# A linear-attention loop on one core: the next tile's cumulative sum, on 64x64 pieces, placed ahead of this tile's key turns, and the block products written to another bank

## The chip, the core and the metric

The kernel is one program on one core of one Trainium2 chip. The metric is the device time of one execution in microseconds (us), lower is better. The engines of the core are named as the profile names them: PE (TensorE matmuls, with PEld for its weight loads), DVE (VectorE), ACT (ScalarE), POOL (GpSimd) and SP (SyncE, which issues the DMAs). PSUM, into which PE writes, has eight banks, `bank[:, 0, :]` to `bank[:, 7, :]`, each 512 float32 wide.

## The reference: what is computed

Four residual layers run on x of shape (4, 256, 256): gated linear attention, a feed-forward with ternary weights, block attention, and the same feed-forward again. That makes 1024 tokens. Only the first layer's loop is touched. Its forward pass, cut to what matters, with 8 heads, 128 key and 32 value dimensions, chunks of 64 tokens and blocks of 16:

```
q, k, v = (hidden_states @ W for W in (Wq, Wk, Wv))
gk = log_sigmoid(hidden_states @ Wgk1 @ Wgk2 + bgk2) / 16
def step(S, inp):                       # one chunk of 64 tokens
    bq, bk, bv, bg = inp
    Bc = cumsum(bg, axis=1); Blast = Bc[:, -1]; eBlast = exp(Blast)
    q_exp = bq * eBlast[:, None]
    k_exp = bk * exp(Blast[:, None] - Bc)
    S_new = eBlast[..., None] * S + einsum('bchd,bche->bhde', k_exp, bv)
    O_inter = einsum('bchd,bhde->bche', q_exp, S_new)
    # in blocks of 16 tokens: sq, sk, sv, sb are bq, bk, bv, Bc cut up
    P = einsum('bjmhd,bjnhd->bjmnh', sq * exp(sb), sk * exp(-sb))
    colsum = tril(P).sum(axis=2)
    return S_new, O_inter + colsum * sv
x = o + hidden_states @ Wg              # then a norm per head, silu, @ Wo
```

## The kernel before, in words

The loop over `n` in `range(NT)` takes 8 tiles of 128 tokens (two chunks of 64 each). Every engine has its own program, written out by hand, and runs it strictly in the order in which it is written; semaphores (`wait_ge` and `then_inc`) tie the engines together. There is no scheduler.

What belongs to tile n, and which engine does it:

- PE `gate(n)` (L359, L362) makes the gate's logits in banks 0 and 1. ACT `magnitude` (L696) and `decay` (L702, L704) and DVE `log_gate` (L964) turn them into the log gates `gS`, signalled as `g_in`. The gates run one tile ahead: `gate(n+1)` stands at the head of iteration n.
- PE `cumsum(n)` (L371) multiplies `gS` by the 128x128 triangular constant, 8 products of 128x128, into banks 2 and 3, head by head. ACT then makes `eN` = exp(-sum) (L754) and `eB` = exp(sum) (L757).
- PE `project` (L379) makes keys and queries, transposed, in bank 4 (heads 0 to 3) and bank 5 (heads 4 to 7), 8 products of 128x128 for each half. DVE multiplies the keys by `eN` to `kk` (L1101). The queries of a half go into the same bank once `kk` of that half has been made.
- ACT copies the queries to `qS` (L768), DVE makes `qq` = `qS` times `eB` (L1120) and copies the last column of each chunk to `eL` (L1124).
- PE makes values and gate in bank 6 (L470), ACT copies them to `vbd` and `vgS` (L779, L782). PE turns `kk` (the key turns, L479) into banks 4 and 5, ACT copies them to `kkT` (L789); only then may the next tile's `project(n+1, Wk, 0)` write bank 4.
- PE's block products (L488), 32 products that each have 32 output partitions, go to bank 2, and DVE masks and sums them (L1132, L1136; `cs_in`).
- In iteration n+1, behind the first half of the keys, PE `add_keys(n)` (L404) puts `kkT` times `vbd` in bank 6; DVE `state(n)` (L1026 to L1030) updates the state; PE `read_state(n)` (L393) reads it into bank 7, between the two halves of the queries; DVE `add_state` (L981) and the norm follow, ACT's `gate_y` is the silu, and in iteration n+2 `turn_y(n)` (L412) and `project_y(n)` (L418) make the layer's output, in bank 7 too.

Beside this, the loop holds work for the next layer: ACT sums the absolute values of the raw feed-forward weights at the end of iteration 0 (L799, `summed`), PE adds them across partitions in iteration 1 (L453), and DVE quantises the weights after `state(n)`, in iterations 1 to 4, a part in each (`quantise(n - 1)`, L1057 and L1058; three large parts and a small one). Iterations 5 and 6 hold norm steps of the next layer on DVE. In iteration 0, `low_rank(2)` (L342) makes the second half of the low-rank gate input in bank 7, and DVE `stack_low(2)` (L1064 to L1068) splits it into `uS` (`us_in`).

PE's order in iteration n (n from 2 to 6) is: `gate(n+1)`, keys half 0, `add_keys(n-1)`, `cumsum(n)`, `turn_y(n-2)`, keys half 1, `project_y(n-2)`, queries half 0, `read_state(n-1)`, queries half 1, values and gate, key turns, block products.

Of the kernel before, what the change touches and what calls it, by code (L numbers as in the profile page):

```python
# [15 lines left out]
P = 128  # L16
# [12 lines left out]
PB = 2 * SC  # L29
GATE = 1.0 / 16.0  # L30
# [24 lines left out]
def build(nc, x, wq, wk, wv, wg, wgk1, wgk2, bgk2, wo, ln_w, ln_b, w1t, w2t, w3t,  # L55
          bwq, bwk, bwv, bwo, const_f, out):
    ctx = ExitStack()
    with ctx:
# [205 lines left out]
        LOW_PARTS = ((6, slice(0, P)), (7, slice(P, HT)), (7, slice(HT, NTOK)))  # L264
# [57 lines left out]
        def _(pe):  # L322
# [9 lines left out]
            def low_rank(i):  # L332

                b, tok = LOW_PARTS[i]
                pe.wait_ge(sems["xnT_in"], KC * (2 if i == 2 else 1))
                if i == 1:
                    pe.wait_ge(sems["wg1s_in"], 1)
                if i == 2:
                    pe.wait_ge(sems["us_in"], 1)
                for k in range(KC):  # L340
                    w = Wg1s[:, k, :, :].rearrange("p s r -> p (s r)") if i else Wg1[:, k, :]
                    last = nc.tensor.matmul(bank[0:GS if i else LOW, b, 0:tok.stop - tok.start], w, xnT[:, k, tok],  # L342
                                            start=(k == 0), stop=(k == KC - 1))
                last.then_inc(sems["u_ps"], 1)

            def gate(n):
                t = ORDER[n]
                if n < 2:
                    pe.wait_ge(sems["u_in"], n + 1)
                else:  # L350
                    pe.wait_ge(sems["us_in"], n // HTT + 1)
                    pe.wait_ge(sems["wg2s_in"], 1)
                    pe.wait_ge(padded, 4)
                if n:
                    pe.wait_ge(sems["g_in"], n)
                for j in range(2):
                    cols = slice(j * 512, (j + 1) * 512)
                    if n < 2:
                        last = nc.tensor.matmul(bank[:, j, :], uT[:, t * P:(t + 1) * P], Wg2[:, cols],  # L359
                                                start=True, stop=True)  # L360
                    else:
                        last = nc.tensor.matmul(bank[:, j, :], uS[:, t * P:(t + 1) * P], Wg2s[:, cols],  # L362
                                                start=True, stop=True)
                last.then_inc(sems["gk_ps"], 1)

            def cumsum(n):
                pe.wait_ge(sems["g_in"], n + 1)
                if n:
                    pe.wait_ge(sems["cs_in"], n)
                for h in range(H):  # L370
                    last = nc.tensor.matmul(bank[:, 2 + h // HH, (h % HH) * P:(h % HH + 1) * P],  # L371
                                            gS[:, h * DK:(h + 1) * DK], tril, start=True, stop=True)
                last.then_inc(sems["bt_ps"], 1)
# [10 lines left out]
            def read_state(n):  # L384
                pe.wait_ge(sems["es_in"], n + 1)
                if n:
# [3 lines left out]
                for h in range(H):  # L390
                    for i in range(P // PB):
                        tok = slice(i * PB, (i + 1) * PB)
                        last = nc.tensor.matmul(bank[tok, 7, h * DV:(h + 1) * DV], qS[:, h, tok],  # L393
                                                eS[:, h, i * PB // CH, :], start=True, stop=True)
                last.then_inc(sems["o_ps"], 1)

            def add_keys(n):
# [3 lines left out]
                for h in range(H):  # L401
                    for i in range(P // PB):
                        d = slice(i * PB, (i + 1) * PB)
# [33 lines left out]
            for n in range(NT):  # L437
# [5 lines left out]
                if n:  # L443
# [3 lines left out]
                    cumsum(n)  # L447
                if n == NT - 1:
                    turn(2, 0, 0, "xT_ps2")
                if n == 1:  # L450
                    pe.wait_ge(summed, len(raw_parts))
                    pe.wait_ge(sems["us_in"], 2)
                    nc.tensor.matmul(bank[:, 7, 0:4], ones[:, :], asum[:, :],  # L453
                                     start=True, stop=True).then_inc(totals, 1)
                if n >= 2:
                    turn_y(n - 2)
# [16 lines left out]
                if n == 0:  # L473
                    pe.wait_ge(sems["eb_in"], 1)
                    turn(1, 1, 2, "xnT_ps")
                for hb in range(2):
# [4 lines left out]
                if n == 0:  # L481
                    low_rank(2)
                pe.wait_ge(sems["qq_in"], 2 * n + 2)
                pe.wait_ge(sems["eb_in"], n + 1)
                for h in range(H):
                    for i in range(P // PB):
                        tok = slice(i * PB, (i + 1) * PB)
                        last = nc.tensor.matmul(bank[tok, 2, h * PB:(h + 1) * PB],  # L488
# [32 lines left out]
            pe.wait_ge(ternary, len(raw_parts))  # L521
            turn_y(NT - 2)
# [3 lines left out]
            pe.wait_ge(sems["cs_in"], NT)  # L526
# [151 lines left out]
        def _(act):  # L678
# [26 lines left out]

            def turned_y(n):
# [40 lines left out]
            for n in range(NT):  # L747
                if 0 < n < NT - 1:
                    magnitude(n + 1)
                act.wait_ge(sems["bt_ps"], n + 1)  # L750
                if n:
                    act.wait_ge(sems["eb_used"], n)
                cum = bank[:, 2:4, :].rearrange("p a (h t) -> p (a h) t", t=P)
                nc.scalar.activation(eN, cum, ACT.Exp, scale=-1.0).then_inc(sems["en_in"], 1)  # L754
                if n >= 2:
                    turned_y(n - 2)
                nc.scalar.activation(eB, cum, ACT.Exp).then_inc(sems["eb_in"], 1)  # L757
                if n == 0:
                    magnitude(1)
# [27 lines left out]
                for hb in range(2):  # L787
                    act.wait_ge(sems["tr_ps"], 2 * n + hb + 1)
                    nc.scalar.activation(kkT[:, hb * HH:(hb + 1) * HH, :].rearrange("p h t -> p (h t)"),  # L789
                                         bank[:, 4 + hb, :], ACT.Copy).then_inc(sems["kkT_in"], 1)  # L790
                if n:
                    gate_y(n - 1)
                if n == 0:
# [103 lines left out]
        def _(dve):  # L897
# [196 lines left out]
            for n in range(NT):  # L1094
# [37 lines left out]
                link(nc.vector.tensor_tensor(pm, bank[:, 2, 0:H * PB].rearrange("p (h t) -> p h t", t=PB),  # L1132
# [278 lines left out]
```

## Time and profile before

| | us |
|---|---|
| median of 3 runs (402.96, 404.92, 405.32) | 404.92 |
| the profiled execution, its device time | 403.09 |
| its span in the trace | 401.3 |
| busy: PE, PEld | 339.2, 217.7 |
| busy: DVE, ACT, POOL | 250.3, 175.8, 36.9 |

The page also shows the granted PE clock in 40 slices, in tenths of full speed: it is full (9) through the first 18 slices or so, in which the loop lies, and between 6 and 9 behind them. The loop runs from about 23 us to about 160 us of the span. In the rows below a first number is the start in us from the span's start, the second the duration in us; a bracket at a row's end is the idle time of the engine ahead of that row and what ended it.

### The profile page before, as it was taken

To read this page: it belongs to the slowest core of one execution; us is meant where nothing else is said; L and a number is where in the kernel's file an instruction comes from. 1 tells how busy PE (TensorE), PEld (TensorE's weight loads), DVE (VectorE), ACT (ScalarE), POOL (GpSimd) and SP (SyncE) were. 2 spreads that over 40 slices of the span, in tenths; PEclk is the share of its full clock that TensorE was granted. 3 is DMA by queue.
4 is the path that set the end of the run, shared out by engine and by line. 5 is a ranking of instruction groups with operands and counts; after the bars stand their busy time and mean duration, and the time that the engine had idled before them with its cause. 6 is when DMAs were issued, how large, how long until landed. Compare 5 with 4: busy or idle time off the path is not lost.

```text
span 401.3 us, 8395 instructions
## 1 busy us (share of the span) xinstructions
PE 339.2 (85%) x3426; PEld 217.7 (54%) x3426; DVE 250.3 (62%) x582; ACT 175.8 (44%) x322; POOL 36.9 (9%) x55
## 2 busy tenths in 40 slices
PE   1899999988999898767979388889499699977897
PEld 1386977868797687424445244455244332433444
DVE  6845767768576875697864744695346553169373
ACT  1448575746556464451352212136235343425260
POOL 3000310101001010300004422400000000000000
PEclk9999999999999999996999769899689886899699
DMA  7950000000000000000000000000000000000002
GB/s 240 317 202 2 2 4 0 3 2 2 3 2 3 2 2 2 3 0 0 1 2 0 1 2 0 1 2 3 1 2 2 1 1 2 0 0 2 26 2 78
DMA packets 8029, 9.23 MB, mean 23 GB/s; under 512 B 2180, under 2 KB 6852, under 8 KB 7992
## 3 DMA queue, kind: packets, MB, share of 16 engines
q1 hardware_dynamic: 7992, 8.71, 6.7%
q8 instruction: 27, 0.44, 0.4%
q14 instruction: 10, 0.08, 0.1%
HBM read 7.59 MB, written 1.05 MB: 22 GB/s over the span
## 4 chain that ended last, share of the span: by engine, by line
PE 54%; DVE 23%; SPq 9%; ACT 8%; issue 4%; DMA 1%; DVEq 0%; ACTq 0%
PE bank L379 11%; SPq L312 9%; PE bank L514 6%; PE bank L599 6%; PE bank L502 5%; PE bank L614 4%; PE bank L624 3%; PE bank L549 3%; PE bank L470 3%; PE bank L582 2%; DVE scratch L1151 2%; DVE region L1159 2%; PE bank L371 2%; PE bank L404 2%; DVE st L926 2%
## 5 line engine op out<-in xcount | busy, mean ns | idle before, releaser
L1227 DVE TENSOR_REDUCE nmx<-bank 128x4 f32<-128x1024 f32 x32 | 38.3, 1217 | 39.1 <-PE bank L582 38.7
L879 ACT ACTIVATE scratch<-bank 128x512 f32<-128x512 f32 x64 | 34.9, 596 | 49.7 <-PE bank L599 49.7
L599 PE MATMUL bank<-region 32*128 32x512 f32 x128 | 44.4, 706 | 7.4 <-DMA region<-nmT 4.5
L502 PE MATMUL bank<-xnT,W 128*128 128x512 f16 (+1 forms) x192 | 43.5, 380 | 2.0 <-DVE scratch L1151 1.9
L582 PE MATMUL bank<-region 32*128 32x256 f32 x256 | 32.9, 411 | 6.8 <-DVE nmx L1227 6.7
L379 PE MATMUL bank<-xnT,Wq 128*128 128x128 f32 x256 | 32.4, 280 | 4.5 <-DVE scratch L1101 4.5
L379 PEld LDWEIGHTS bank<-xnT,Wq 128*128 128x128 f32 x256 | 29.9, 192 | 7.4 <-DVE scratch L1101 7.0
L379 PE MATMUL bank<-xnT,Wk 128*128 128x128 f32 x256 | 32.4, 281 | 1.3 <-ACT scratch L789 1.3
L514 PE MATMUL bank<-W,region 128*128 128x256 f16 x192 | 28.9, 303 | 5.3 <-DVE region L1159 5.2
L379 PEld LDWEIGHTS bank<-xnT,Wk 128*128 128x128 f32 x256 | 30.8, 196 | 4.7 <-ACT scratch L789 3.9
L502 PEld LDWEIGHTS bank<-xnT,W 128*128 128x128 f16 (+1 forms) x192 | 18.4, 100 | 26.2 <-issue 8.2
L807 ACT ACTIVATE scratch<-bank 128x512 f32<-128x512 f32 (+1 forms) x24 | 14.3, 596 | 35.1 <-PE bank L502 33.9
L582 PEld LDWEIGHTS bank<-region 32*128 32x128 f32 x256 | 21.8, 194 | 14.1 <-DVE nmx L1227 10.0
L599 PEld LDWEIGHTS bank<-region 32*128 32x128 f32 x128 | 14.6, 204 | 26.2 <-ACT scratch L879 10.8
L514 PEld LDWEIGHTS bank<-W,region 128*128 128x128 f16 x192 | 17.8, 105 | 16.8 <-issue 11.5
L328 PE MATMUL bank<-cf,xn 128*128 128x128 f32 x64 | 10.7, 316 | 15.1 <-DVE xn L949 15.1
L1151 DVE SCALAR_TENSOR_TENSOR scratch<-bank,scratch 128x512 f32<-128x512 f32 (+1 forms) x24 | 16.5, 688 | 10.0 <-ACT scratch L807 9.8
L549 PE MATMUL bank<-Wqkv,xnT 128*128 128x512 f32 x32 | 20.5, 781 | 1.2 <-ACT xnT L682 1.2
L614 PE MATMUL bank<-scratch,vo 128*32 128x512 f32 x128 | 18.1, 691 | 2.3 <-DVE scratch L1241 2.3
L855 ACT ACTIVATE region<-bank 128x512 f32<-128x512 f32 x8 | 4.8, 597 | 34.7 <-PE bank L561 34.7
L1164 DVE SCALAR_TENSOR_TENSOR Xe<-bank,Xo 128x256 f32<-128x256 f32 x16 | 6.8, 423 | 19.1 <-PE bank L514 19.0
L1331 POOL TENSOR_TENSOR y<-vgS,cs 128x256 f32<-128x256 f32 x8 | 4.9, 618 | 145.2 <-DVE cs L1136 145.2
(142 smaller groups left out, 564.3 us busy)
## 6 DMA issues: line engine op xcount, KB each, us to landing
region<-nmT SPq DMA_DIRECT2D x128, 0.5 KB
Wk<-in_wk SPq DMA_DIRECT2D x1, 1024.0 KB, 6.8
Wq<-in_wq SPq DMA_DIRECT2D x1, 1024.0 KB, 6.8
out<-Xe SPq DMA_DIRECT2D x8, 128.0 KB, 1.7
region<-in_w1t SPq DMA_DIRECT2D x1, 704.0 KB, 8.3
region<-in_w2t SPq DMA_DIRECT2D x1, 704.0 KB, 9.5
region<-in_w3t SPq DMA_DIRECT2D x1, 640.0 KB, 9.7
Xe<-in_x SPq DMA_DIRECT2D x4, 128.0 KB, 2.1
```

The source lines that it names most:

```text
L312: sp.dma_start(qT[j * VT + HD:j * VT + HD + 1, :, t * P + k * 32:t * P + (k + 1) * 32], nmT[k * 32 + j * QB:k * 32 + (j + 1) * QB, t, :]). ...
L379: last = nc.tensor.matmul(bank[:, 4 + hb, (h % HH) * P:(h % HH + 1) * P], w[:, k, h * DK:(h + 1) * DK], xnT[:, k, t * P:(t + 1) * P], star ...
L502: last = nc.tensor.matmul(bank[0:r, up_bank(g) + j, :], w[:, k, m * P:m * P + r], xp[:, k, c * HT:(c + 1) * HT], start=(k == 0 and part == ...
L514: last = nc.tensor.matmul(bank[:, 6 + t % 2, 0:D], hp[0:r, m, t * P:(t + 1) * P], W3[0:r, m, :], start=(m == 0 and part == 0), stop=(m == ...
L549: last = nc.tensor.matmul(bank[:, 4 + t % 2, :], xnT[:, k, t * P:(t + 1) * P], Wqkv[:, k, :], start=(k == 0), stop=(k == KC - 1))
L582: last = nc.tensor.matmul(bank[:, 2 * (p % 2) + j % 2, i * T:(i + 1) * T], qT[rows, 2 * half + i, k0 + qt * P:k0 + (qt + 1) * P], kT[rows, ...
L599: nc.tensor.matmul(dst, kT[rows, half, k0 + kt * P:k0 + (kt + 1) * P], qT[rows, 2 * half:2 * half + 2, k0:k0 + T], start=True, stop=True). ...
L614: last = nc.tensor.matmul(bank[j * VT:(j + 1) * VT, 7, :], vo[:, b * TT + kt, 2 * j + hw, :], prob[:, (GROUP * w + 2 * kt + j // 2) % SLOT ...
L807: nc.scalar.activation(sg[0:r, g % 2, :], bank[0:r, up_bank(g), :], ACT.Sigmoid, scale=1.0 / XS).then_inc(sems[f"sig_in{s}"], 1)
L879: nc.scalar.activation(prob[:, u % SLOTS, i, :], bank[:, 4 + s % 3, :], ACT.Exp, scale=HD ** -0.5).then_inc(sems["prob_in"], 1)
L1151: nc.vector.scalar_tensor_tensor(out=hf[0:r, g % 2, :], in0=bank[0:r, up_bank(g) + 1, :], scalar=HS / XS, in1=sg[0:r, g % 2, :], op0=ALU.m ...
L1227: nc.vector.tensor_reduce(to[:, 2 * pair:2 * pair + 2, half, :], bank[:, b0:b0 + 2, :].rearrange("p j (i k) -> p j i k", i=2), AX_X, ALU.m ...
```

## The change

`cumsum(n+1)` stands in iteration n, behind values and gate and ahead of the key turns (in iteration 0: behind `low_rank(2)`, ahead of the block products); only `cumsum(0)` keeps its place. Each cumulative sum takes 32 products of 64x64 (two chunks of tokens by two halves of the key dimension, for 8 heads) instead of 8 of 128x128; the zero quarters of the triangle are left out, and chunk 0 lies in bank 2, chunk 1 in bank 3. ACT's `eN` and `eB` of tile n+1 (`falling`, `rising`) stand behind `kkT` of tile n, with `gate_y(n-1)` between them. The block products go to bank 7, with the waits that this needs: for `o_used` ahead of them, for `cs_in` ahead of `turn_y` and `read_state`. `add_keys` and `read_state` take 16 products with 64 output partitions instead of 32 with 32. `low_rank(2)` writes bank 0 instead of 7, and `gate(n)` for n of 2 and more waits for `us_in` 2.

```
-        LOW_PARTS = ((6, slice(0, P)), (7, slice(P, HT)), (7, slice(HT, NTOK)))
+        LOW_PARTS = ((6, slice(0, P)), (7, slice(P, HT)), (0, slice(HT, NTOK)))
...
                 if i == 2:
-                    pe.wait_ge(sems["us_in"], 1)
+                    pe.wait_ge(sems["g_in"], 2)
...
-                    pe.wait_ge(sems["us_in"], n // HTT + 1)
+                    pe.wait_ge(sems["us_in"], 2)
...
             def cumsum(n):
                 pe.wait_ge(sems["g_in"], n + 1)
                 if n:
-                    pe.wait_ge(sems["cs_in"], n)
+                    pe.wait_ge(sems["eb_in"], n)
+                if n == 1:
+                    pe.wait_ge(sems["xnT_in"], 2 * KC)
                 for h in range(H):
-                    last = nc.tensor.matmul(bank[:, 2 + h // HH, (h % HH) * P:(h % HH + 1) * P],
-                                            gS[:, h * DK:(h + 1) * DK], tril, start=True, stop=True)
+                    for c in range(2):
+                        tok = slice(c * CH, (c + 1) * CH)
+                        for d in range(0, DK, CB):
+                            last = nc.tensor.matmul(bank[d:d + CB, 2 + c, h * CH:(h + 1) * CH],
+                                                    gS[tok, h * DK + d:h * DK + d + CB], tril[tok, tok],
+                                                    start=True, stop=True)
...
             def read_state(n):
                 pe.wait_ge(sems["es_in"], n + 1)
+                pe.wait_ge(sems["cs_in"], n + 1)
...
-                    for i in range(P // PB):
-                        tok = slice(i * PB, (i + 1) * PB)
+                    for c in range(2):
+                        tok = slice(c * CH, (c + 1) * CH)
                         last = nc.tensor.matmul(bank[tok, 7, h * DV:(h + 1) * DV], qS[:, h, tok],
-                                                eS[:, h, i * PB // CH, :], start=True, stop=True)
+                                                eS[:, h, c, :], start=True, stop=True)
...
                     add_keys(n - 1)
-                    cumsum(n)
...
                 if n == 0:
                     pe.wait_ge(sems["eb_in"], 1)
                     turn(1, 1, 2, "xnT_ps")
+                elif n + 1 < NT:
+                    cumsum(n + 1)
...
                 if n == 0:
                     low_rank(2)
+                    cumsum(1)
                 pe.wait_ge(sems["qq_in"], 2 * n + 2)
+                if n:
+                    pe.wait_ge(sems["o_used"], n)
...
-                        last = nc.tensor.matmul(bank[tok, 2, h * PB:(h + 1) * PB],
+                        last = nc.tensor.matmul(bank[tok, 7, h * PB:(h + 1) * PB],
...
                                          bank[:, 4 + hb, :], ACT.Copy).then_inc(sems["kkT_in"], 1)
+                if n + 1 < NT:
+                    falling(n + 1)
                 if n:
                     gate_y(n - 1)
+                if n + 1 < NT:
+                    rising(n + 1)
```

The order of the instructions on PE, from the values and gate of one middle iteration to the second half of the next one's keys. The names are the tensor written and the tensors read. Before:

```order
L470 MATMUL bank<-Wvg,xnT 128x512 x2
L479 MATMUL bank<-cf,scratch 128x128 x8
L488 MATMUL bank<-scratch 32x32 x32
L362 MATMUL bank<-Wg2s,uS 128x512 x2
L379 MATMUL bank<-xnT,Wk 128x128 x8
L404 MATMUL bank<-vbd,scratch 32x64 x32
L371 MATMUL bank<-cf,scratch 128x128 x8
L412 MATMUL bank<-cf,yS 128x128 x2
L379 MATMUL bank<-xnT,Wk 128x128 x8
```

And with the change, on the same stretch (line numbers of the changed program):

```order
L479 MATMUL bank<-Wvg,xnT 128x512 x2
L377 MATMUL bank<-cf,scratch 64x64 x32
L490 MATMUL bank<-cf,scratch 128x128 x8
L502 MATMUL bank<-scratch 32x32 x32
L363 MATMUL bank<-Wg2s,uS 128x512 x2
L386 MATMUL bank<-xnT,Wk 128x128 x8
L412 MATMUL bank<-vbd,scratch 64x64 x16
L420 MATMUL bank<-cf,yS 128x128 x2
L386 MATMUL bank<-xnT,Wk 128x128 x8
```

The cumulative sum has moved from between `add_keys` and `turn_y` to between the values and the key turns, one tile earlier, and has four times the instructions.

ACT's order at the end of iteration 0 and the start of iteration 1, from the copies of the turned keys on. Before:

```order
L789 ACTIVATE scratch<-bank 128x512 x2
L799 ACTIVATE region,asum<-region 128x1408 x2
L799 ACTIVATE region,asum<-region 128x1280
L799 ACTIVATE region,asum<-region 64x256
L696 ACTIVATE scratch<-bank 128x1024
L754 ACTIVATE scratch<-bank 128x1024
L757 ACTIVATE scratch<-bank 128x1024
```

And with the change:

```order
L816 ACTIVATE scratch<-bank 128x512 x2
L725 ACTIVATE scratch<-bank 128x1024
L733 ACTIVATE scratch<-bank 128x1024
L830 ACTIVATE region,asum<-region 128x1408 x2
L830 ACTIVATE region,asum<-region 128x1280
L830 ACTIVATE region,asum<-region 64x256
L710 ACTIVATE scratch<-bank 128x1024
```

The two exponentials of tile 1 (L754 and L757 before, L725 and L733 now) have moved ahead of the four weight sums.

## Rows read from the trace of the kernel before

**Rows 1.** Chain that ended last, tile 4: start us, us, engine and line.

```profile
92.02 1.07 PE bank L404 x64
...
95.81 0.90 DVE region L1057
96.73 1.57 DVE W L1058
98.32 0.70 DVE scratch L1101
...
101.12 0.69 PE bank L393 x50
...
103.79 1.73 PE bank L470 x4
...
107.91 2.05 PE bank L379 x16
```

**Rows 2.** Timeline, PE where it waited: start us, us, engine, line, tile [idle before].

```profile
63.00 2.05 PE L379 MATMUL bank<-xnT,Wq 128*128 128x128 f32 x16 [0.90 <-DVE scratch L1101]
...
81.13 2.05 PE L379 MATMUL bank<-xnT,Wq 128*128 128x128 f32 x16 [1.36 <-DVE scratch L1101]
...
107.91 2.05 PE L379 MATMUL bank<-xnT,Wk 128*128 128x128 f32 x16 [0.28 <-ACT scratch L789]
...
140.22 1.14 PE L479 MATMUL bank<-cf,scratch 128*128 128x128 f32 x8 [0.47 <-ACT scratch L768]
...
141.95 0.76 PE L488 MATMUL bank<-scratch 128*32 128x32 f32 x64 [0.58 <-DVE scratch L1120]
```

**Rows 3.** Chain that ended last, PE in tiles 0, 5 and 7.

```profile
23.56 1.80 PE bank L371 x16
...
110.99 1.98 PE bank L371 x16
...
113.19 1.79 PE bank L379 x16
...
115.84 1.78 PE bank L379 x16
...
147.96 0.87 PE bank L328 x8
...
151.70 1.78 PE bank L379 x16
```

**Rows 4.** Timeline of tiles 0 and 1, all engines.

```profile
36.20 1.41 ACT L799 ACTIVATE region<-region 128x1408 f32<-128x1408 f32 x1
...
37.48 0.69 DVE L1064 CAST uS<-bank 96x512 bf16<-96x512 f32 x1 [4.44 <-issue]
...
38.04 0.59 PE L362 MATMUL bank<-Wg2s,uS 99*128 99x512 bf16 x2
...
39.44 0.75 DVE L1068 SCALAR_TENSOR_TENSOR uS<-uS,cf,Xo 96x512 bf16<-96x512 bf16 x1
...
40.96 0.19 ACT L799 ACTIVATION_READ_ACCUMULATOR region<-region 64x1 f32 x1
...
43.27 0.28 PE L453 MATMUL bank<-asum,ones 128*128 128x4 f32 x2
...
44.39 1.02 ACT L757 ACTIVATE scratch<-bank 128x1024 f32<-128x1024 f32 x1
...
54.17 2.05 PE L379 MATMUL bank<-xnT,Wk 128*128 128x128 f32 x16
```

**Rows 5.** Forms: durations ns min/median/max, first and last start us, tile and shape.

```profile
L404 PE MATMUL bank<-vbd,scratch x64: 219/219/243, 92.0 to 92.8; 128*32 128x64 f32 x64
L404 PEld LDWEIGHTS bank<-vbd,scratch x64: 106/110/110, 92.0 to 92.8; 128*32 128x32 f32 x64
...
L582 PE MATMUL bank<-region x16: 374/374/478, 256.9 to 257.6; 32*128 32x256 f32 x16
...
L371 PEld LDWEIGHTS bank<-cf,scratch x128: 186/192/192, 23.3 to 147.6; 128*128 128x128 f32 x128
```

More of the change, by code:

```diff
@@ L29 @@
 PB = 2 * SC
+CB = 64
 GATE = 1.0 / 16.0
@@ L401, in add_keys @@
                 for h in range(H):
-                    for i in range(P // PB):
-                        d = slice(i * PB, (i + 1) * PB)
+                    for i in range(DK // CB):
+                        d = slice(i * CB, (i + 1) * CB)
                         last = nc.tensor.matmul(bank[d, 6, h * 2 * DV:(h + 1) * 2 * DV], kkT[:, h, d],
@@ L452, in _ @@
                     pe.wait_ge(sems["us_in"], 2)
+                    pe.wait_ge(sems["cs_in"], 1)
                     nc.tensor.matmul(bank[:, 7, 0:4], ones[:, :], asum[:, :],
@@ L455, in _ @@
                 if n >= 2:
+                    pe.wait_ge(sems["cs_in"], n)
                     turn_y(n - 2)
@@ L521, in _ @@
             pe.wait_ge(ternary, len(raw_parts))
+            pe.wait_ge(sems["cs_in"], NT)
             turn_y(NT - 2)
@@ L525, in _ @@
             read_state(NT - 1)
-            pe.wait_ge(sems["cs_in"], NT)
             up(2, 1)
@@ L704, in decay, with falling, rising @@
                 nc.scalar.activation(absb, expb, ACT.Ln, bias=1.0).then_inc(sems["lng_in"], 1)
+            def falling(n):
+                act.wait_ge(sems["bt_ps"], n + 1)
+                if n:
+                    act.wait_ge(sems["kk_in"], 2 * n)
+                nc.scalar.activation(eN.rearrange("p h (c t) -> p h c t", t=CH),
+                                     bank[:, 2:4, :].rearrange("p c (h t) -> p h c t", t=CH), ACT.Exp,
+                                     scale=-1.0).then_inc(sems["en_in"], 1)
+            def rising(n):
+                if n:
+                    act.wait_ge(sems["eb_used"], n)
+                nc.scalar.activation(eB.rearrange("p h (c t) -> p h c t", t=CH),
+                                     bank[:, 2:4, :].rearrange("p c (h t) -> p h c t", t=CH),
+                                     ACT.Exp).then_inc(sems["eb_in"], 1)
             def turned_y(n):
@@ L749, in _ @@
                     magnitude(n + 1)
[L750 to L754, printed above, removed]
+                if n == 0:
+                    falling(0)
+                    rising(0)
+                    magnitude(1)
                 if n >= 2:
                     turned_y(n - 2)
-                nc.scalar.activation(eB, cum, ACT.Exp).then_inc(sems["eb_in"], 1)
-                if n == 0:
-                    magnitude(1)
                 if n + 1 < NT:
@@ L1131, in _ @@
                 dve.wait_ge(sems["p_ps"], n + 1)
-                link(nc.vector.tensor_tensor(pm, bank[:, 2, 0:H * PB].rearrange("p (h t) -> p h t", t=PB),
+                link(nc.vector.tensor_tensor(pm, bank[:, 7, 0:H * PB].rearrange("p (h t) -> p h t", t=PB),
                                              submask[:, None, :].broadcast_to([P, H, PB]), ALU.mult))
```

## The prediction

> **What bounds the kernel now.** I read the page first: PE is busy 85% of the span, so a change that takes work from PE looks good at once. But the loop has 8 tiles with different limits, and the question for each is which wait ends last. So I read the chain that ended last through the loop, then the timeline of single tiles with PE's waits.
>
> In tile 4 the chain goes: `add_keys` ends on PE at 92.02 + 1.07 = 93.09. Then DVE updates the state, quantises a part of the weights (0.90 + 1.57 = 2.47) and makes `kk` of half 0, which ends at 99.02; only then may PE start the queries [rows 1]. That is 5.93 us on DVE. PE has 4.9 us of work in the same stretch (the same stretch of tile 5, where PE does not wait: 110.99 to 115.84 is 4.85 [rows 3]), the cumulative sum among it, and idles for the rest: 0.90 us in tile 2, 1.36 in tile 3 [rows 2], and about as much in tile 4. **So in tiles 2, 3 and 4 the old place of the cumulative sum lies in the shadow of DVE.** Only in tiles 5 and 7 is that place on the path.
>
> From the values and gate on it is different. In tile 4 they end at 103.79 + 1.73 = 105.52, and the next tile's keys start at 107.91, 2.39 us later [rows 1]. ACT's chain (`vbd`, `vgS`, the root, `kkT`) releases them, but PE waited only 0.28 us there [rows 2]: the key turns, the block products and the gate fill the rest. There is almost no room for more PE work, and that is where the cumulative sum goes.
>
> **The change part by part.**
>
> *Price of the new cumulative sum.* No row of before has a 64x64 tile. The nearest rows: `add_keys` with four tiles of 32 columns starts 64 instructions with 64 moving columns between 92.0 and 92.8, some 13 ns each, and holds PE for 1.07 us; four tiles of 32 rows with 256 moving columns start 16 in 0.7 us, 47 ns each [rows 5]. Both fit four tiles at work at once, by columns or by rows. The new sum also has 64 instructions of 64 columns on four tiles (32 products, two passes each), so I take `add_keys`' price, 1.05 us. Behind 32-column tiles a block of 16 full matmuls takes 1.98 instead of 1.80 [rows 3], so I add 0.15 for the restart of the key turns: 1.2. Bounds: PE work as cheap as `read_state`'s 64 instructions in 0.69 [rows 1] below, only two of four tiles at work, 2.1, above.
>
> The Trainium skill, "TensorE: Matmul & The Clock Gate", section "Wait — 56ns, not 53.3ns?", says that matmuls never start closer than about 25 ns apart. By that the sum would take 64 x 25 = 1.6 us and the tiles would cost 0.55 more each. The 13 ns of the row speak against it; that the new form keeps to the row isn't shown yet.
>
> *`add_keys` and `read_state`.* Half the instructions, twice the columns. Weight loads last 110 ns for 32 columns and 192 for 128 [rows 5], 0.85 ns a column, so 55 ns of loading for 64 columns. Each of the two column groups has 16 loads, 0.87 us in all. `add_keys` streamed 64 x 13 = 0.85 before and stays. `read_state` held PE for 0.69 [rows 1] and should come to about 1.0: +0.3. Bounds: 0 (loads not the limit) and +0.5.
>
> *Tile 0 and tile 1.* The first cumulative sum is on the path (1.80 [rows 3]) and falls to 1.05: about -0.8. Then two things are late. First, `gate(2)` now waits for `stack_low(2)`, because both use bank 0: DVE runs it from 37.48 to 40.19, where `gate(2)` started at 38.04 before [rows 4]. It would put tile 1's keys 2.1 later. Second, and later still: `cumsum(1)` follows `low_rank(2)`, whose end is just ahead of 37.48, and takes until 38.5; the two exponentials (1.02 each, a little overlapped, 2.0) until 40.5; and behind these stand ACT's four weight sums, which ran from 36.20 to 41.15, 4.95 us [rows 4]. They end at 45.4, less the 0.8 gained: 44.6. PE's L453 needs them and started at 43.27 [rows 4]; behind it in PE's order stand keys half 1 and all the rest. That is +1.4. With `read_state` +0.3, and the new sum ahead of the key turns (1.2, less PE's wait there, of the size of 0.3), tile 2 should start at 56.5 to 56.7 instead of 54.17 [rows 4]: **+2.4**.
>
> *Tiles 2, 3 and 4.* Front part: the chain through state, quantisation and `kk` is unchanged; the sum's going frees PE and only lengthens its wait. 0. `read_state`: +0.3. End: 1.2 of new PE work less the 0.28 of wait, +0.9. Together +1.2 each: **+3.6**. ACT does not help: `kkT` could have been there at the old time, it is PE that is late. `falling` ahead of `gate_y` makes DVE's `silu_y` later by about half a microsecond against the tile's start; it is hidden, as DVE then waits for `add_keys` anyway, which is 3.1 behind the start of the tile's keys.
>
> *Tile 5* has the small quantised part. DVE's chain is 5.93 less 2.47 plus under 1 for the small part, some 4.2, against the old 4.85: -0.7. Then +0.3 and +0.9: **+0.5**.
>
> *Tile 6* has norm steps on DVE, and PE waits there 0.47 ahead of the key turns and 0.58 ahead of the block products [rows 2]. The new sum fits into these, and so does `read_state`: **0**.
>
> *Tile 7* has no next tile, so its own sum goes and none comes. Before, `add_keys` ended at 147.96 - 1.98 = 145.98 and the queries started at 151.70, 5.72 later [rows 3]. Without the sum, but with the 0.19 restart falling to what follows, 5.72 - 1.98 + 0.19 = 3.93; DVE's chain without quantisation (5.93 - 2.47 = 3.46) lies below. -1.8, and +0.3 for `read_state`: **-1.5**.
>
> *Behind the loop* the last `read_state` stands in the chain: **+0.3**.
>
> Sum: 2.4 + 3.6 + 0.5 + 0 - 1.5 + 0.3 = **+5.3**. Against the profiled execution's own 403.09 that is 408.4. The median of the runs shown lies 1.8 above the profiled one, and the runs spread over 2.4; I shift by a part of it and say **409.0**.
>
> **The rivals.**
>
> *Dearer tiles.* Two of four tiles at work, or a floor per matmul as in the rule above. For it: no row has 64x64 tiles, and two row tiles write the same partitions in two banks. Against it: both kinds of tiling run four at once [rows 5]. With 1.6 to 2.1 for the sum the ends of tiles 1 to 5 pay 0.55 to 1.05 more: +2.8 to +5.3, 411.8 to 414.
>
> *Cheaper tiles.* The sum at 0.69 plus a small restart, and `read_state` at its old price. The end of a tile then pays 0.75 - 0.28 = 0.5 instead of 0.9 (five tiles: -2.0), and `read_state` gives back 0.3 in six places (-1.8): 5.3 - 3.8 = +1.5, 405 to 406.
>
> *It pays in every tile (the other side).* If PE bound every tile from `add_keys` to the queries, each of tiles 1 to 7 would save 1.8 there and lose 0.9 and 0.3 at its end: -0.6 x 7 = -4.2, and with the 0.8 of tile 0 398 to 399. It decides at the point where DVE's chain is shorter than PE's 4.85, that is with a quantised part under 1.4 us; the rows show 2.47, so it can hold only if DVE's work goes elsewhere, and nothing in the change moves it.
>
> *Nothing to see.* The delay of the weight sums might be absorbed, since ACT's later work in tile 1 has slack up to its own log gates: then tile 1 gives +1.0 instead of +2.4, 407.
>
> **How the numbers follow.** Chances: my forecast, with or without that absorption, 0.55; cheaper tiles 0.22; dearer tiles 0.15; paying in every tile, or a like gain, 0.08. The range from 405.0 to 412.5 holds the forecast, the cheaper case and the near half of the dearer one, and leaves out about 0.17. About 1% of the time, 4 us, is what a measurement of this kernel can tell from no change. The bound is at 409 against the median, 407.1 against the profiled execution, so the forecast lies on both sides of it: most of the forecast and the dearer case count as slower (0.52), the rest and the cheaper case as the same (0.42), the remainder as faster (0.06).
>
> **What the profile after would show.** Right: PE's wait ahead of the queries in tiles 2 to 4 grows to about 3 us, with DVE's `kk` as its releaser; the stretch from values and gate to the next keys is 3.3 us instead of 2.4, with no wait of PE in it; L461 (the old L453) starts about 1.4 later and waits for ACT; tile 7 is 1.5 shorter. Wrong: the 32 products of the sum in more than 1.3 or less than 0.8 us; `read_state` still at 0.69; the keys after the block products still waiting for ACT's `kkT`; quantisation no longer ahead of `kk` in the chain. A clock below full within the loop would make the sum void; the page shows none before.

## The result, and the profile after

| | before | with the change |
|---|---|---|
| median of 4 runs, us | 405.12 | 412.56 |
| lowest and highest, us | 402.96, 405.32 | 411.98, 414.68 |
| profiled execution, span, us | 401.3 | 410.5 |
| mean granted PE clock over the span | 0.928 | 0.917 |

The ratio is 1.0273, with a 95% interval of 1.0183 to 1.0363: the change makes the kernel slower, by more than was forecast (409.0, range 405.0 to 412.5). Whether it is slower by more than 2% the interval leaves open. Here and below a ratio rests on a kernel's fast executions alone, while the profiles of experiments 1, 2, 6, 7 and 9 are of slow ones, more than 1.5% above the shortest of their kernel.

Where the time went shows when one compares the start of `add_keys` (L404 before, L412 now) tile by tile. It is the one PE block that follows the first half of the keys in each tile, so its starts cut the loop into tiles. (Start in us of the PE row of this block in the timeline of either kernel; tile n is the stretch that begins with the `add_keys` of iteration n.)

| iteration | before | after | later by | tile longer by |
|---|---|---|---|---|
| 1 | 40.35 | 41.57 | 1.22 | +0.86 |
| 2 | 56.15 | 58.23 | 2.08 | +1.21 |
| 3 | 73.82 | 77.11 | 3.29 | +2.68 |
| 4 | 91.95 | 97.92 | 5.97 | +2.64 |
| 5 | 109.89 | 118.50 | 8.61 | +0.45 |
| 6 | 126.39 | 135.45 | 9.06 | +1.62 |
| 7 | 144.87 | 155.55 | 10.68 | -1.42 |
| behind the loop | 160.85 | 170.11 | 9.26 | |

From the last row to the end both need the same: 401.3 - 160.85 = 240.45 and 410.5 - 170.11 = 240.39. So the whole difference of 9.2 us lies ahead of the last `add_keys`: 1.22 up to the first one, and 8.04 between the first and the last.

The chain that ended last, through tile 4 of the changed kernel (start us, us, engine and line); it answers to [rows 1]:

```profile
91.13 1.72 PE bank L479 x4
92.85 1.09 PE bank L377 x64
93.94 1.02 PE bank L490 x8
94.96 0.69 PE bank L502 x50
95.65 0.55 PE bank L363 x2
96.21 1.78 PE bank L386 x16
97.99 1.11 PE bank L412 x32
...
101.81 0.90 DVE region L1088
...
102.73 1.56 DVE W L1089
...
104.32 0.70 DVE scratch L1132
...
105.06 3.58 PE bank L386 x16
108.64 1.06 PE bank L401 x32
```

Two things are to be seen. From the values and gate (end 92.85) to the next tile's keys (96.21) PE is in the chain without a gap: 3.36 us, where ACT's chain of 2.39 stood before [rows 1]; the cumulative sum (L377) is 1.09 of it. And the 16 matmuls of the first half of the queries (105.06, L386) take 3.58 us. Before, and in the other tiles of this loop except 3 and 6, such a block takes about 2. The timeline of PE shows what stood ahead of these blocks in tiles 2, 3, 4 and 6 (in brackets the wait); it answers to [rows 2]:

```profile
65.11 2.05 PE L386 MATMUL bank<-xnT,Wq 128*128 128x128 f32 x16 [2.71 <-DVE scratch L1132]
...
84.45 3.64 PE L386 MATMUL bank<-xnT,Wq 128*128 128x128 f32 x16 [3.17 <-DVE scratch L1132]
...
105.06 3.58 PE L386 MATMUL bank<-xnT,Wq 128*128 128x128 f32 x16 [2.97 <-DVE scratch L1132]
...
142.40 3.68 PE L386 MATMUL bank<-xnT,Wq 128*128 128x128 f32 x16 [2.78 <-DVE scratch L1132]
```

And the busy time and granted clock in stretches that hold these blocks (us, then each engine's busy time, the granted PE clock behind POOL's):

```profile
65.00:68.20 3.20, 3.09 (x49) 2.93 (x49) 2.12 (x4) 0.00 (x0) 0.00 (x0) 1.00 0.00 0
84.40:88.10 3.70, 3.65 (x19) 3.53 (x20) 2.06 (x3) 0.00 (x0) 0.00 (x0) 0.54 0.00 0
105.00:108.60 3.60, 3.54 (x18) 3.42 (x18) 2.07 (x4) 0.00 (x0) 0.00 (x0) 0.54 0.02 5
...
142.30:146.10 3.80, 3.70 (x20) 3.58 (x20) 3.56 (x13) 0.00 (x0) 0.00 (x0) 0.55 0.00 0
```

In three of the four tiles PE came back from its wait at the lower of its two clocks, 1.2 instead of 2.4 GHz, and ran the queries at half speed: 3.64, 3.58 and 3.68 us instead of 2.05, together 4.75 us. The kernel before waits 0.90 and 1.36 in tiles 2 and 3 [rows 2] and 1.16 and 0.96 in tiles 4 and 6, and its granted clock is 1.00 throughout the loop:

```profile
99.07 2.05 PE L379 MATMUL bank<-xnT,Wq 128*128 128x128 f32 x16 [1.16 <-DVE scratch L1101]
...
133.31 2.05 PE L379 MATMUL bank<-xnT,Wq 128*128 128x128 f32 x16 [0.96 <-DVE scratch L1101]
...
20.00:180.00 160.00, 146.06 (x2399) 118.47 (x2398) 111.87 (x251) 94.07 (x170) 15.10 (x20) 1.00 0.05 15
```

The rest, 9.26 - 4.75 = 4.5 us, is close to the forecast's sum of 5.3.

The delay in tile 1, in the timeline of the changed kernel; it answers to [rows 4]:

```profile
38.44 0.75 DVE L1099 SCALAR_TENSOR_TENSOR uS<-uS,cf,Xo 96x512 bf16<-96x512 bf16 x1
...
39.25 0.60 PE L363 MATMUL bank<-Wg2s,uS 99*128 99x512 bf16 x2 [1.07 <-DVE uS L1099]
39.38 1.38 ACT L830 ACTIVATE region<-region 128x1408 f32<-128x1408 f32 x1
...
44.10 0.19 ACT L830 ACTIVATION_READ_ACCUMULATOR region<-region 64x1 f32 x1
...
44.34 0.39 PE L461 MATMUL bank<-asum,ones 128*128 128x4 f32 x2 [1.62 <-ACT region L830]
```

`gate(2)` waits for `stack_low(2)`, and the sum across partitions (L461) waits 1.62 us for ACT's weight sums and starts at 44.34 instead of 43.27.

### The profile page after: what moved, and what is told of

Read it like the earlier page. It is cut to its first block, busy times and chain, and to the rows that moved or that the text cites. A ratio compares the mean times of both kernels' runs of the same rounds, so it can differ in the third digit from the quotient of the medians.

```text
span 410.5 us, 8144 instructions
## 1 busy us (share of the span) xinstructions
PE 339.9 (83%) x3298; PEld 218.7 (53%) x3298; DVE 252.4 (61%) x582; ACT 174.7 (43%) x322; POOL 36.3 (9%) x55
## 3 DMA queue, kind: packets, MB, share of 16 engines
HBM read 7.59 MB, written 1.05 MB: 21 GB/s over the span
## 4 chain that ended last, share of the span: by engine, by line
PE 60%; DVE 20%; SPq 9%; ACT 6%; issue 3%; DMA 1%; DVEq 0%; ACTq 0%
PE bank L386 13%; SPq L313 9%; PE bank L528 6%; PE bank L613 6%; PE bank L516 5%; PE bank L628 4%; PE bank L479 3%; PE bank L638 3%; PE bank L563 3%; PE bank L377 2%; PE bank L596 2%; PE bank L401 2%; DVE scratch L1182 2%; DVE region L1190 2%; PE bank L412 2%
## 5 line engine op out<-in xcount | busy, mean ns | idle before, releaser
L386 PE MATMUL bank<-xnT,Wq 128*128 128x128 f32 x256 | 37.1, 306 | 12.7 <-DVE scratch L1132 12.7
L386 PEld LDWEIGHTS bank<-xnT,Wq 128*128 128x128 f32 x256 | 34.5, 217 | 15.9 <-DVE scratch L1132 15.5
L386 PEld LDWEIGHTS bank<-xnT,Wk 128*128 128x128 f32 x256 | 30.5, 193 | 1.6 <-issue 0.7
L386 PE MATMUL bank<-xnT,Wk 128*128 128x128 f32 x256 | 31.3, 276 | 0.0
L750 ACT ACTIVATE ysq<-yb 128x256 f32<-128x256 f32 x8 | 3.3, 415 | 49.8 <-DVE yb L1018 49.8
```

The costliest lines, as they stand in the source:

```text
L386: last = nc.tensor.matmul(bank[:, 4 + hb, (h % HH) * P:(h % HH + 1) * P], w[:, k, h * DK:(h + 1) * DK], xnT[:, k, t * P:(t + 1) * P], star ...
```

## The experiments

Two theories stood at the start. **C, the clock**: the longer wait ahead of the queries lets the clock fall, and the block behind it runs at half speed; the rest is the place of the sum. **W, the work**: the loss is that of new and smaller PE work (more instructions, more changes of tile form), and the slow blocks have another reason or cost nothing.

**1. PE kept busy in the wait.** An addition to the changed kernel:

```
                 if n >= 2:
                     project_y(n - 2)
+                if n in (2, 3, 4, 6):
+                    pe.wait_ge(sems["eb_in"], n + 1)
+                    for h in range(H):
+                        nc.tensor.matmul(bank[:, 2 + h // HH, (h % HH) * P:(h % HH + 1) * P],
+                                         Wk[:, 0, h * DK:(h + 1) * DK], xnT[:, 0, t * P:(t + 1) * P],
+                                         start=True, stop=True)
```

> The changed kernel, with 8 more products of 128x128 (16 matmul instructions, their result is not used) on PE ahead of the first half of the queries in tiles 2, 3, 4 and 6, in PE's wait for DVE. Theory C (the wait of some 3 us lets the clock fall, and the queries behind it run at half speed): the wait falls from 2.7 to 3.2 us to about 1, the granted clock stays 1.0 through the loop, the 16 instructions of the queries take 2.05 instead of 3.6 in tiles 3, 4 and 6, and the time falls by 3 x 1.6 = 4.8 us to about 407.5. Rival W (the queries are slow for another reason, or the clock's fall costs nothing on the path): 412 to 413, or more, since PE only has more to do.

Measured: ratio to before 1.0076 (1.0003 to 1.015), against 1.0273 for the change alone; median 409.07 of 10 runs that spread from 402.64 to 411.99; the profiled execution took 411.77. The timeline of PE, tiles 2, 3, 4 and 6 again:

```profile
65.84 2.05 PE L386 MATMUL bank<-xnT,Wq 128*128 128x128 f32 x16 [0.93 <-DVE scratch L1138]
...
85.07 2.05 PE L386 MATMUL bank<-xnT,Wq 128*128 128x128 f32 x16 [1.39 <-DVE scratch L1138]
...
104.10 2.05 PE L386 MATMUL bank<-xnT,Wq 128*128 128x128 f32 x16 [1.19 <-DVE scratch L1138]
...
139.88 2.05 PE L386 MATMUL bank<-xnT,Wq 128*128 128x128 f32 x16 [0.99 <-DVE scratch L1138]
```

More work on PE, and all four blocks are back at 2.05. From the first `add_keys` (42.29) to the last (166.19) are 123.90 us, with the change alone 128.54: 4.64 less, against 4.75 of slow blocks. W falls: it allowed no gain, and asked for 412 or more. Yet the profiled execution, with a span of 410.0, is hardly shorter, because behind the last `add_keys` it needs 243.8 instead of 240.4 us; a stretch at the start of the feed-forward there has a mean granted clock of 0.61:

```profile
168.90:172.00 3.10, 3.10 (x11) 1.37 (x10) 2.02 (x5) 1.67 (x2) 1.84 (x4) 0.61 0.02 5
```

In this execution the loop's gain was mostly lost again behind the loop. The runs of 402.64 to 404.83 were not profiled, so which stage is shorter in them is not shown.

**2. The same cause in the kernel before.** Its DVE chain made longer, in the three large quantised parts:

```
-            link(nc.vector.tensor_scalar(below, r, thr[0:rows, 3 + k:4 + k], None, ALU.is_lt))
+            for _ in range(3 if j < 3 else 1):
+                link(nc.vector.tensor_scalar(below, r, thr[0:rows, 3 + k:4 + k], None, ALU.is_lt))
```

> The kernel before, with the first operation of each of the three large quantised parts done three times (the same result each time), +1.9 us on DVE in tiles 2, 3 and 4; nothing else changes. PE's wait ahead of the queries grows from 0.9, 1.36, 1.16 to 2.8, 3.3, 3.1. Without an effect of the wait on the clock: 403.1 + 5.7 = 408.8 and the queries still take 2.05. Theory C: the clock falls to half behind two or three of the waits, the queries behind take about 3.6, the time is 411 to 413.5.

Measured: median 417.09 of four runs (408.25 to 418.60); there is no ratio for it. The profile (span 416.5), tiles 2 to 4:

```profile
65.72 3.48 PE L379 MATMUL bank<-xnT,Wq 128*128 128x128 f32 x16 [2.87 <-DVE scratch L1102]
...
87.39 3.78 PE L379 MATMUL bank<-xnT,Wq 128*128 128x128 f32 x16 [3.33 <-DVE scratch L1102]
...
110.18 3.56 PE L379 MATMUL bank<-xnT,Wq 128*128 128x128 f32 x16 [3.37 <-DVE scratch L1102]
```

The kernel before, with nothing of the change in it, shows the slow blocks once its waits are as long. First to last `add_keys` are 132.42 us instead of 120.50: 11.9 more, of which 5.8 are DVE's (the repeated operation lasts 2.93, 2.93 and 2.73 us instead of 0.95, 0.95 and 0.89) and most of the rest is slow blocks (in tile 3 the block behind the next one is slow too, 2.65 instead of 2.05, and what stands between them). The run of 408.25 is what 5.8 us of DVE work alone would give. It was not profiled, so that the clock stayed up in it is only a reading of its mean clock, 0.933 against 0.898. By itself this experiment shows that such blocks come without the change, not that they come in every execution.

**3. The place alone.** The changed kernel with its sums in 8 products of 128x128, as before:

```
-                    for c in range(2):
-                        tok = slice(c * CH, (c + 1) * CH)
-                        for d in range(0, DK, CB):
-                            last = nc.tensor.matmul(bank[d:d + CB, 2 + c, h * CH:(h + 1) * CH],
-                                                    gS[tok, h * DK + d:h * DK + d + CB], tril[tok, tok],
-                                                    start=True, stop=True)
+                    last = nc.tensor.matmul(bank[:, 2 + h // HH, (h % HH) * P:(h % HH + 1) * P],
+                                            gS[:, h * DK:(h + 1) * DK], tril, start=True, stop=True)
```

> The changed kernel with its new order, but the cumulative sums as before in 8 products of 128x128 into banks 2 and 3. Place theory (new PE work behind the values lies on the path in tiles 1 to 5): each end of a tile is 0.9 longer, and tile 0 0.8 longer: 412.3 + 4.5 + 0.8 = 417 to 418. Rival (the small tiles and their switches cost the time): the same or less, 410 to 412.

Measured: 1.0443 (1.0358 to 1.0528), median 420.98. The small tiles are not the cost; without them the kernel is 8 us slower still. But its size was mis-set. Tile 5, where no block is slow, takes 17.49 us instead of 16.95: +0.54, not +0.9. The sum holds PE for 0.70 more, and its neighbours for 0.16 less: in tile 3 the values take 1.71 instead of 1.82 and the key turns 0.97 instead of 1.02. Tile 1, where ACT's weight sums come later still, takes 1.20 more. What made the total pass the 418 is the clock again: four blocks of queries are slow here, one of them in part, among them both of tile 4:

```profile
109.78 3.79 PE L382 MATMUL bank<-xnT,Wq 128*128 128x128 f32 x16 [2.97 <-DVE scratch L1126]
...
115.34 3.78 PE L382 MATMUL bank<-xnT,Wq 128*128 128x128 f32 x16
```

**4. The size alone.** The kernel before, with its order, and the sums as in the change (`falling` and `rising` of the change's layout, at their old places):

```
-                    last = nc.tensor.matmul(bank[:, 2 + h // HH, (h % HH) * P:(h % HH + 1) * P],
-                                            gS[:, h * DK:(h + 1) * DK], tril, start=True, stop=True)
+                    for c in range(2):
+                        tok = slice(c * CH, (c + 1) * CH)
+                        for d in range(0, DK, 64):
+                            last = nc.tensor.matmul(bank[d:d + 64, 2 + c, h * CH:(h + 1) * CH],
+                                                    gS[tok, h * DK + d:h * DK + d + 64], tril[tok, tok],
+                                                    start=True, stop=True)
```

> The kernel before, with its order, and only the cumulative sums in 32 products of 64x64, chunk by chunk in banks 2 and 3. Size theory: a sum holds PE for 1.1 instead of 1.98; that shows in tiles 0, 5 and 7 only, -0.8 each, -2.4 in all, 401 for a run that was 403.1 before; in tiles 2 to 4 and 6 PE's wait ahead of the queries grows to about 1.8 to 2.3 us and the clock stays 1.0 there. If waits of 2 us are enough for the clock to fall: up to +1.6 for each of four tiles, 405 and more.

Measured: 0.9885 (0.9788 to 0.9981), median 399.8; the profiled span is 400.2. That this part of the change pays by itself is likely but not clear: its four runs (397.24 to 401.93) overlap with those of the kernel before in the same comparison (398.53 to 405.38). The waits in tiles 2, 3, 4 and 6 grew to 1.64, 2.10, 1.90 and 1.70, and one of them was enough for a partial fall of the clock:

```profile
79.63 2.69 PE L383 MATMUL bank<-xnT,Wq 128*128 128x128 f32 x16 [2.10 <-DVE scratch L1105]
```

Tile 7 is 0.74 shorter, as expected, tile 5 only 0.3 (16.21 instead of 16.50), and tile 1 is 0.31 shorter too; tile 3, with the slow stretch, is 1.42 longer. From the first to the last `add_keys` that leaves 120.57 us against 120.50, and the 1.1 us by which the profile is shorter lie ahead of the first one.

This run also holds the plainest evidence for the forecast's main reading. The sum is some 0.9 shorter in every tile, yet tiles 2, 4 and 6 take 17.68, 17.93 and 18.47 us, against 17.67, 17.94 and 18.48 before: there the sum's old place is off the path.

**5. `read_state` and `add_keys` narrow again.** In the changed kernel both take 32 products with 32 output partitions, as before (`for i in range(P // PB)` in the place of `for c in range(2)` and `for i in range(DK // CB)`).

> The changed kernel with add_keys and read_state again in 32 products with 32 output partitions. Theory: read_state falls from 1.05 to 0.69 in each of 8 tiles, hidden in tile 6: -2.5, 410 from 412.3, if the clock falls in the same three tiles. If the wider products are as cheap once the switch is counted: 412.

Measured: 1.0162 (1.0089 to 1.0235), median 410.23. First to last `add_keys` are 126.29 us, 2.25 less than the 128.54 of the change. In tile 2, where neither kernel has a slow block, the two halves of the queries start 2.68 us apart, with the change 3.04: the wider products of `read_state` are a loss of 0.36 there. This profile has its slow blocks elsewhere, though: one in tile 1, behind a wait of 1.66, and none in tile 6, behind 2.79:

```profile
45.12 0.39 PE L461 MATMUL bank<-asum,ones 128*128 128x4 f32 x2 [1.66 <-ACT region L830]
45.37 3.66 PE L386 MATMUL bank<-xnT,Wk 128*128 128x128 f32 x16
...
142.71 2.05 PE L386 MATMUL bank<-xnT,Wq 128*128 128x128 f32 x16 [2.79 <-DVE scratch L1132]
```

**6. The cover taken away.** DVE's quantisation moved out of the chain from `add_keys` to `kk`, in the changed kernel:

```
                 if n + 1 < NT:
                     log_gate(n + 1)
+                    if 2 <= n < 2 + len(raw_parts):
+                        quantise(n - 2)
...
-                if 1 <= n <= len(raw_parts):
-                    quantise(n - 1)
```

> The changed kernel with DVE's quantisation of the weights moved from behind the state (ahead of kk) to behind the next log gate (ahead of add_state), in tiles 2 to 5. If the place of the sum only costs because DVE's chain covers its old place: DVE's way from add_keys to kk falls from 5.9 to 3.5 us, PE's wait ahead of the queries to under 0.5 in tiles 2 to 5, the clock stays full in tiles 3 and 4. Time: 412.3 - 3 x 2.45 - 0.8 - 2 x 1.6 = 401. add_state comes 1.7 later, which should lie beside the values and the new sum. If that delay is on the path, up to 1.5 of each tile comes back: 405 to 407. Rival (PE's small tiles are the cost): 409 or more.

Measured: 0.996 (0.9896 to 1.0023), median 401.96 of 10 runs. First to last `add_keys` are 116.77 us, 11.8 less than with the change. PE's waits ahead of the queries of tiles 2 to 5 are 0.2 or none. The later `add_state` costs little: the turned output waits 0.26 and 0.23 for DVE in tiles 3 and 4, which take 0.5 more than tiles 2 and 5 (16.59 and 16.53 against 16.06 twice). Tile 1 has a slow block (3.54) behind a wait of 1.61, and tile 6 has none behind 2.77. The forecast's reading of tiles 2 to 4 holds: what made the old place free was DVE's chain.

**7. The same move in the kernel before.**

> The same move of the quantisation in the kernel before. PE's waits of 0.9, 1.36 and 1.16 ahead of the queries in tiles 2 to 4 go (-3.4), but add_state comes 2.0 later and with no sum between values and key turns vbd and kkT come about 1 us later in each of the three tiles (+3): 402 to 403 against 403.1 for before. If the delay stays hidden: 399.7.

Measured: median 406.79 of four runs (398.1 to 407.55); there is no ratio for it. In the trace the waits ahead of the queries are gone from tiles 2 to 4, but first to last `add_keys` are 121.63 us instead of 120.50. The ends of the tiles grew by more than the fronts lost: +1.1 instead of -0.4. The later `add_state` needs something to hide it, and in this order nothing stands there; ahead of the key turns PE now waits:

```profile
70.19 1.15 PE L479 MATMUL bank<-cf,scratch 128*128 128x128 f32 x8 [1.43 <-ACT scratch L768]
```

Experiments 6 and 7 together show what the whole change is worth once DVE's part is out of the way: 116.77 us from the first to the last `add_keys` with it, 121.63 without it. It gains 4.9 us there, where it loses 8.0 with the quantisation in its old place.

**8. ACT's weight sums first.** In the changed kernel the block with L799 (now L830) goes ahead of `falling(n + 1)`.

> The changed kernel with ACT's four weight sums of tile 0 ahead of the two exponentials of tile 1, as they stood before. L461 starts 1.7 to 2 earlier and no longer waits for ACT; kk of tile 1 then waits for the later exponential, so tile 1 gains about 0.8 only: 411.5 from 412.3. If the sums' delay was hidden: 412.3.

Measured: 1.0356 (1.0214 to 1.0499), median 415.45: slower than the change, not faster. Tile 1 did what was expected, 16.08 us from `add_keys` to `add_keys` instead of 16.66, and L461 starts at 42.54 without a wait. But in tile 2, which had been spared, both blocks of queries and all between them are slow:

```profile
64.41 3.78 PE L386 MATMUL bank<-xnT,Wq 128*128 128x128 f32 x16 [2.71 <-DVE scratch L1132]
...
69.98 3.78 PE L386 MATMUL bank<-xnT,Wq 128*128 128x128 f32 x16
```

That tile takes 23.20 us instead of 18.88. The same wait of 2.71 that cost nothing in the changed kernel costs 4.3 us here; it began at 61.70 instead of 62.40.

**9. Three edits together.** Quantisation moved, `read_state` and `add_keys` narrow, weight sums first.

> The changed kernel with three edits of the earlier runs together: the quantisation behind the log gate, read_state and add_keys in 32 products with 32 output partitions, and ACT's weight sums ahead of the exponentials of tile 1. By the sum of parts from the run with the quantisation moved, whose last add_keys starts at 159.4: 2.2 from read_state, 0.7 from the sums, 1.5 from a fall of the clock in tile 1 that goes: last add_keys at 155, and with the 240.4 us that all kernels take from there 397 in device time, or 400 where the clock falls in the stage behind the loop. Rival (the parts hide each other): 400 to 402.

Measured: 0.9788 (0.9699 to 0.9876), median 398.69. The last `add_keys` starts at 155.91. One wait is left, in tile 6, and behind it the queries are slow:

```profile
129.02 3.54 PE L386 MATMUL bank<-xnT,Wq 128*128 128x128 f32 x16 [2.79 <-DVE scratch L1132]
```

**10. That wait removed too.** To the kernel of 9:

```
                 dve.wait_ge(sems["eb_used"], n + 1)
+                if n == NT - 3:
+                    norm_steps(2, 0, 10)
...
-                if n == NT - 3:
-                    norm_steps(2, 0, 10)
```

> The same, with the ten norm steps of the next layer, which stand behind the state ahead of kk in tile 6, moved in front of scale_y in iteration 5, where DVE waits 1.5 for the root. PE's wait of 2.8 ahead of the queries of tile 6 falls to under 1, with no fall of the clock; scale_y and the state come 1 later. The time falls by 1 to 2 us against the run without it: 395 to 396. If DVE's later norm steps bound tile 6 in any case: no difference.

Measured: 0.9682 (0.9616 to 0.9747), median 392.39 against 404.8 for the kernel before in the same comparison. It beats both kernels. First to last `add_keys` are 110.66 us, and the clock is full in the loop:

```profile
126.80 1.96 PE L386 MATMUL bank<-xnT,Wq 128*128 128x128 f32 x16
...
20.00:160.00 140.00, 131.09 (x2745) 108.44 (x2745) 103.16 (x224) 86.19 (x157) 14.58 (x20) 1.00 0.05 17
```

The step from 9 to 10 is 3.55 us within the loop (114.21 to 110.66), not the 1 to 2 expected. 1.5 of it is the slow block that goes; the rest is the norm steps, which now fill a wait of DVE. The profiled span is shorter by more, 387.7 against 397.5: the stage behind the last `add_keys` takes 235.0 instead of 241.6 us, with a granted clock of 0.90 instead of 0.87 from 160 us on. Nothing in that stage was changed, and no run shows why it is shorter. Against the kernel before, whose span is 401.3, the last `add_keys` starts 8.2 us earlier and the stage behind it is 5.4 shorter, so only the 8.2 can be put down to the edits.

## Why the prediction was wrong

**The direction held, and so did most terms of the sum; one that was put at nothing did not.** The forecast was +5.3 us on 403.1 and the profile shows +9.2.

- *What bounds the tiles.* Held. In tiles 2 to 4 the old place was covered by DVE's chain: experiment 4 shortens the sum there and tiles 2 and 4 do not get shorter, and experiment 6 takes the cover away and the loss goes with it. Beside tiles 5 and 7 the old place was on the path in tile 1 too, by 0.3 us (experiment 4).
- *Price of the new sum.* Held: 1.09 us against 1.05, so its 64 instructions are 17 ns apart on average. The Trainium skill, "TensorE: Matmul & The Clock Gate", section "Wait — 56ns, not 53.3ns?", has a floor of about 25 ns between the starts of two matmuls, from which an estimate is 64 x 25 = 1.6 us for the sum; the row, 1.09 us, disagrees. From the values to the next keys are 3.36 us with no wait, against 3.3.
- *`read_state`.* The number held: 1.06 us against 1.0; experiment 5 gives 2.25 back over seven tiles. Its reason is not shown. It took a weight load of 64 columns at 55 ns, by the slope between 32 and 128 columns alone, without the part that both rows share; those loads last 138 ns at the median in the changed kernel, overlapped, and no run shows what sets the 1.06.
- *Tiles 0 and 1.* +2.08 up to the second tile against +2.4. Both new waits were there; L461 starts 1.07 later, forecast 1.4. That the sum comes so close is in part luck: kernels whose code is the same up to the first `add_keys` start it anywhere from 40.35 to 41.10 (before, experiments 2 and 7) and from 41.57 to 42.63 (the change, experiments 1, 5 and 6).
- *Tile 2*: +1.21, forecast +1.2. *Tile 5*: +0.45, forecast +0.5. *Tile 7*: -1.42, forecast -1.5. *Behind the loop*: -0.1, forecast +0.3. The 0.3 is there at first: the end of the last `read_state` in the chain lies 7.15 us behind the start of the last `add_keys`, before 6.78. Further on the stage gives it back, and where is open.
- *Tiles 3 and 4*: +2.68 and +2.64, forecast +1.2. *Tile 6*: +1.62, forecast 0. **This is the step that failed**: "the sum's going frees PE and only lengthens its wait. 0." The waits of tiles 3 and 4 grew from 1.36 and 1.16 to 3.17 and 2.97, and that of tile 6 from 0.96 to 2.78. The forecast itself named about 3 us for it. PE came back from three of these waits at 1.2 GHz, and that put 1.6 on each tile, 4.75 us. Experiment 1 shortens the waits and the 4.6 us go; experiment 2 lengthens them in the kernel before and the slow blocks come. A lengthened wait of an engine off the path was costed at nothing, though this engine is on the path directly behind it.

The forecast did write that a clock below full in the loop would make the sum void, and took the row of before as the answer. But a full clock before says nothing for a loop whose waits the change itself makes twice as long. The Trainium skill, "TensorE: Matmul & The Clock Gate", section "HAM oscillation — how this bites in real kernels", warns that idle gaps between bursts of matmuls bring the clock down. This case agrees in kind (2.97 us of wait, then 3.58 instead of 2.05).

The rivals: *dearer tiles* gave the right total, 411.8 to 414, for the wrong reason. *Cheaper tiles* and *it pays in every tile* did not come. The condition of the last, a quantised part out of DVE's chain, is what experiments 6 and 7 build, and there the change does pay, 4.9 us.

What stays open is which wait brings the clock down. All eleven waits of 2.87 to 3.37 us in the loops of these profiles did. 1.64, 1.70 and 1.90 in experiment 4 did not, 2.10 did in part. 2.71 in tile 2 did not with the change and did in experiment 8; 2.79 in tile 6 did in experiment 9 and did not in experiment 5; in tile 1 waits of 1.66 and 1.61 did in experiments 5 and 6, while 1.62 with the change and in experiment 1, and 2.28 in experiment 3, did not; 0.9 to 1.4 never did. Among these shorter waits length alone does not decide. No run here separates it from the moment at which the wait falls, or from what ran ahead of it.

## What to carry to other kernels

Work taken out of a place where its engine waits anyway is not free to remove on PE: ask how long the wait gets, and price the block behind it at half clock too (here behind every wait of 2.87 us and more, and behind some of 1.6 to 2.8). Before moving work between two places, read for each which engine's chain ends last there; here the better move was that of another engine's work. Moving DVE's quantisation alone took the changed kernel from a ratio of 1.0273 to 0.996, and with three more edits it came to 0.9682. And small parts of a change should be timed by themselves: the 64x64 sums alone came to 0.9885, while the wider `read_state` costs some 0.36 us a tile.

## What the runs showed of the hardware

- The fp32 matmuls on 64x64 tiles overlap: 64 instructions with 64 columns each take 1.09 us. An estimate from [rows 3]: 16 full matmuls of 128 columns take 1.79 us, or 0.87 ns a column, so that 64 of 64 columns one after the other would take 3.6 us. That is 3.3 times 1.09, so on average more than three of them were at work at a time, and not two.
- In `read_state`, 32 instructions with 64 output partitions and 32 columns take 1.06 us, and 64 instructions with 32 output partitions 0.69. Half as many instructions with twice the weight columns were slower.
- The clock's fall costs as much as it does because it hits a whole block: 16 matmuls at 3.38 to 3.79 us instead of 2.05 (2.69 to 3.07 where the fall was partial), in the worst case two blocks and what is between them (4.3 us in experiment 8).
- Behind the last `add_keys` an unchanged stage took 240.4 to 240.6 us in six of the profiles, with loops from 120.50 to 135.24 us ahead of it; 243.0 to 243.8 in experiments 1, 2, 6 and 7, 241.6 in 9, which are the five profiles set apart under the result; and 235.0 in 10. Whether the edits ahead of it or the execution's own scatter makes the difference is not shown.
- Single runs of one kernel lie up to 10 us apart (408.25 to 418.60 in experiment 2, 402.64 to 411.99 in experiment 1), more than most of the edits above are worth. Tiles that an edit leaves alone repeat far better: tiles 1, 5, 6 and 7 take 15.80, 16.50, 18.48 and 15.98 us in the kernel before and the same within 0.01 in experiments 2 and 7. So the tile's own length in the trace was the surer measure.
